# Looks 22 units ahead instead of 24, and the row maxima turned in the seventh pair instead of the sixth

## The edit

The looks run 22 units ahead instead of 24, so the last look unit whose reduction precedes `row_maxima` falls at u = 10 of a step instead of u = 8. The turn is at the start of unit 12 (pair 6, the seventh) instead of unit 10. GpSimd does `minus_maxima` behind the second `read_chunk` and the third `fill_ends` of the step instead of ahead of them. Ahead of some chunk reads GpSimd also waits for a look of the slot's earlier use to have been read.

```diff
-            LOOK_AHEAD = 24
+            LOOK_AHEAD = 22
...
-            TURN_AT = 10
+            TURN_AT = 12
...
                     chunk = (step + BAND_STEPS) * NM + quarter - 3
+                    if chunk >= NM and (step <= 0 or quarter == 0) and chunk < G * NM:
+                        pool.wait_ge(s_seen, cnt(i, HG * UNITS, HG * (4 * (chunk - NM) + 1)))
+                        pool.sem_inc(s_passed, 1)
                     if 0 <= chunk < G * NM:
                         read_bands(i, chunk)
...
                     fill_ends(i, step, 1)
-                    if 0 <= step + 1 < G:
-                        minus_maxima(i, step)
                     read_chunk(i, step, 1)
                     if step == -2:
                         load_queries(pool, 0, 2)
                     fill_ends(i, step, 2)
+                    if 0 <= step + 1 < G:
+                        minus_maxima(i, step)
                     read_chunk(i, step, 2)
```

## What the kernel has to compute

```python
qh, kh, vh = heads(x @ in_proj_weight.T + in_proj_bias)
qh = qh / math.sqrt(d)
scores = einsum('bhid,bhjd->bhij', qh, kh)
rel = clip(pos[None, :] - pos[:, None], -64, 64) + 64
bias = take_along_axis(einsum('bhid,rd->bhir', qh, rel_pe), rel, axis=-1)
attn = softmax(scores + bias, axis=-1)
x = layernorm(x + einsum('bhij,bhjd->bhid', attn, vh) @ out_w.T + out_b)
h = gelu(x @ bw1.T + b1)          # bw = mean(|w|) * sign(w), by rows
x = layernorm(x + h @ bw2.T + b2)
```

## The kernel as it stood

| what | before |
|---|---|
| median of 3 runs | 2361.8 us (2358.59 to 2363.89) |
| the profiled execution's own time | 2361.56 us |
| its span in the trace | 2359.6 us |
| PE busy | 2227.5 us, 94% |
| DVE busy | 1739.1 us, 74% |
| ACT busy | 1573.1 us, 67% |
| POOL busy | 1085.8 us, 46% |
| first and last of 7 turns between 1000 and 1200 us | 1021.3 and 1183.0 us |

### One profiled run, no edit

The page is one execution under the profiler, slowest core; times in us unless marked ns, Lnnn a source line. Parts: engine busy times, 40 slices in busy tenths (PEclk is TensorE's granted clock), DMA queues, the critical chain, the costliest instruction groups (busy, mean ns, idle before and its releaser), DMA issues. The chain is left out here.

```text
span 2359.6 us, 47824 instructions
## 1 busy us (share of the span) xinstructions
PE 2227.5 (94%) x14580; PEld 1261.9 (53%) x14580; DVE 1739.1 (74%) x3447; ACT 1573.1 (67%) x2192; POOL 1085.8 (46%) x1803
## 2 busy tenths in 40 slices
PE   8996899999999999999999999999999998899997
PEld 5563444444444444444444444444444443688886
DVE  4443777777777777777777777777777772788885
ACT  3433377777777777777777777777777776466766
POOL 1001444554445544455445545454554431567663
PEclk9998599999999999999999999999999999899999
DMA  9997777777777777777777677777777752333421
GB/s 305 400 352 265 204 208 202 210 214 211 206 207 208 208 213 209 210 203 208 212 209 212 201 208 215 209 208 202 210 213 209 209 178 73 100 102 111 111 65 45
DMA packets 334570, 468.55 MB, mean 199 GB/s; under 512 B 89797, under 2 KB 262550, under 8 KB 334486
## 3 DMA queue, kind: packets, MB, share of 16 engines
q0 software_dynamic: 120960, 215.78, 33.9%
q1 hardware_dynamic: 204358, 243.32, 32.7%
q10 hardware_dynamic: 9168, 8.52, 1.1%
HBM read 244.73 MB, written 221.25 MB: 197 GB/s over the span
## 5 line engine op out<-in xcount | busy, mean ns | idle before, releaser
L933 ACT ACTIVATE probs<-weigh_ps 128x1024 f32<-128x1024 f32 x1024 | 1048.9, 1025 | 471.8 <-PE weigh_ps L1100 468.0
L985 DVE CUSTOM_DVE_ANT_1 ring_ps<-ring_ps,band_all 128x512 f32<-128x512 f32 x1008 | 681.0, 716 | 263.8 <-PE ring_ps L1061 263.6
L1061 PE MATMUL ring_ps<-keys,queries 48*128 48x512 f32 x2048 | 827.1, 468 | 40.1 <-DVE partial_max L974 14.0
L1100 PE MATMUL weigh_ps<-queries,keys 50*128 50x512 f32 (+3 forms) x2688 | 751.0, 385 | 1.3 <-ACT probs L933 0.6
L974 DVE TENSOR_REDUCE partial_max<-ring_ps 128x2 f32<-128x1024 f32 x512 | 627.7, 1226 | 112.3 <-PE ring_ps L1061 80.8
L1061 PEld LDWEIGHTS ring_ps<-keys,queries 48*128 48x128 f32 x2048 | 370.7, 187 | 524.7 <-issue 398.9
L1117 PE MATMUL sum_ps<-probs,values 128*32 128x512 f32 x4096 | 546.6, 605 | 0.1
L839 POOL COPY carried<-carried 128x252 f32<-128x252 f32 x430 | 159.3, 396 | 568.2 <-ACT carried L922 568.2
L1085 PE MATMUL weigh_ps<-ident,band_all 128*128 128x128 f32 x2048 | 363.2, 290 | 19.3 <-ACT carried L922 16.5
L1100 PEld LDWEIGHTS weigh_ps<-queries,keys 50*128 50x128 f32 x2688 | 356.3, 186 | 14.9 <-ACT probs L933 9.5
L1085 PEld LDWEIGHTS weigh_ps<-ident,band_all 128*128 128x128 f32 x2048 | 213.6, 141 | 249.9 <-ACT probs L933 104.6
(11 more groups left out here) (119 smaller groups left out, 1857.3 us busy)
## 6 DMA issues: line engine op xcount, KB each, us to landing
band_scr<-carried SPq DMA_DIRECT2D x256, 512.0 KB, 4.8
band_all<-band_scr POOLq DMA_DIRECT2D x128, 512.0 KB, 5.4
band_all<-band_scr POOLq DMA_DIRECT2D x128, 256.0 KB, 4.4
keys<-k_scr POOLq DMA_DIRECT2D x128, 240.0 KB, 8.1
k_scr<-k_parts SPq DMA_DIRECT2D x16, 1792.0 KB, 9.8
q_scr<-q_parts SPq DMA_DIRECT2D x16, 1024.0 KB, 10.4
queries<-q_scr POOLq DMA_DIRECT2D x128, 128.0 KB, 3.8
o_scr<-weighted_s SPq DMA_DIRECT2D x64, 256.0 KB, 7.6
```

The source lines that it names most:

```text
L933: nc.scalar.activation(probs[:, u % PROBS], weigh_ps[weigh_of["scores", at]][:], ACT.Exp).then_inc(s_pr, 1)
L985: nc.vector.tensor_tensor_reduce(out=both, in0=both, in1=bias, scale=1.0, scalar=LOWEST, op0=ALU.add, op1=ALU.max, accum_out=partial_max[: ...
L1061: nc.tensor.matmul(dst, query_rows(c, h, ROWS, tile * P, (tile + 1) * P), key_rows(c, h, ROWS, c0, c0 + 512), start=True, stop=True, tile_ ...
L1100: last = nc.tensor.matmul(weigh_ps[weigh_of["scores", at]][:, h, e0 * P:e1 * P], key_rows(c, h, QROWS, k0, k0 + P), query_rows(c, h, QROWS ...
```

## Timing with the edit

The kernel now needs 2.2% more time.

The change makes the kernel slower: 2412.2 us (median of 4 runs) against 2361.9 us, a ratio of 1.0215 with a 95% interval of 1.0202 to 1.0228, 50.3 us.

The account below looks back on a forecast made before the run. The prediction took TensorE to bound the steady attention. It summed 2361.8 us, plus 64 x 0.7 = 45 us of waits at the turns, minus 2 us at the ends, to 2405 us, range 2368 to 2428.

Parts of the forecast that it names:

- TensorE is the bound, so a wait is paid at each step: Steady attention: TensorE, busy 586.59 of 600 us, is the bound; whatever makes it wait is paid once a step, 64 times.
- The fill would come first and hold the turn by 0.83 us, 0.8 us more than before: At the turn: GpSimd subtracts only after pair 5's band copy and fill; TensorE waits some 0.83 us, 0.8 more than now.
- A little is given back, 0.1 us a step: In each step VectorE and ScalarE catch up while TensorE waits, giving back an estimated 0.1 us.
- The two ends would save 2 us: At the two ends, two look-only and two weighing-only units merge into two full ones, saving 2 us in all.
- The way to the other side, the fill over before the row maxima arrive,: Pair 5's copy and fill end before row maxima arrive; no wait added, about 2358 us; faster by over 0.2%: 0.10.
- The new wait of GpSimd passes at once: On GpSimd: the new waits for looks already read should pass at once.

Follow-up runs that it names:

- the longer fill: The changed kernel with the third fill's GpSimd copies made a second time, into a tile nothing reads, ahead of the subtractions: 2487.65 us, ratio 1.0535.

## Review

### Why the prediction was right, and which of its terms were not

The prediction was 2405 us, slower; measured were 2412.2 us. Once in each step TensorE transposes the negated row maxima, here called the turn, between two look products; GpSimd negates and splits the maxima for it. **The main cause is GpSimd's program order.** GpSimd fills the ends of the bands of the pair ahead of the turn before it negates and splits the row maxima, and TensorE, which takes its work in order and is the bound of the attention stage, stands for it at every turn: 63.2 us in 62 waits, against 0.3 us before. With the subtractions put back ahead of that fill, and all else of the change kept, the kernel took 2364.5 us, 1.0021 times the time before instead of 1.0215: 0.0194 x 2361 = 46 of the 50 us. With the looks 24 units ahead but the fill still in front it took 2409.67 us, so the order alone, without the shorter look-ahead, carries the loss. The shorter look-ahead adds a little: with the subtractions first, the kernel took 2364.5 us with the looks 22 units ahead and 2358.51 us with 24.

- **TensorE is the bound, so a wait is paid at each step.** Held. Its busy time in 600 us of the steady attention fell from 586.59 to 565.36 at an unchanged granted clock, and what it lost stands in its waits at the turn.
- **The fill would come first and hold the turn by 0.83 us, 0.8 us more than before.** The mechanism held, the size was low: 1.02 us. The sum took the end of the pair ahead of the turn from the trace before, where that pair still began with a turn: its last look ended 0.81 us after the band copy that releases the fill (1104.93 to 1105.74). Without the turn in the pair the last look ends 0.59 us after the copy (1099.35 to 1099.94), so TensorE is at the turn 0.2 us earlier in relation to the fill. A pair from which an operation is taken away isn't the pair in the trace.
- **A little is given back, 0.1 us a step.** Too low as well: 1.02 us of wait, 0.03 us of it there before, made the turns only 0.71 us further apart, so 0.28 us came back. A part is seen in the turn's own pair: from the turn to the band transposes of the next pair there are 3.31 us after (1100.97 to 1104.28) and 3.55 before (1102.12 to 1105.67). Before, ScalarE copied the turned maxima at 1103.04, 0.9 us behind the turn's start, and the second look had to wait for that copy; after, ScalarE stood ready and copied 0.3 us behind it. The two errors have opposite signs, which is why 0.7 us a step came out as 0.71. That the sum fitted is partly luck.
- **The two ends would save 2 us.** This step missed. The units themselves are saved: two look-only units (2.9 us, from VectorE's reduction at 242.14 to the one two units on, at 245.03) and two weighing-only units (TensorE's last weighted-sum product starts 29.1 us behind the last turn instead of 31.8, so 2.7 us) give way to two full ones (2 x 26.95 / 16 = 3.4 us), 2.2 us less in all. But VectorE's first look needs the first bands back from DRAM. Its wait for them before,

```profile
DVE partial_max L974 <- DMA band_all<-band_scr: 20.5, 1, 20.5
```

and after,

```profile
DVE partial_max L977 <- DMA band_all<-band_scr: 22.5, 1, 22.5
```

is 2 us longer. Its first reduction starts 22.2 us behind TensorE's first band product (219.98 to 242.14) and not 20.2 us (217.22 to 237.39); the other profiled kernels show 22.3 us with the looks 22 units ahead and 20.2 with 24, so these 2.0 us, which the prediction put at nothing, come with the shorter look-ahead. With it one more pair of bands is made ahead of the first look, and SyncE issues the write of that band chunk 15.1 us behind the first band product instead of 23.7 us, soon after GpSimd issues the first two reads at 14.4; these land 5.0 and 6.8 us after their issue instead of 3.6 and 4.9. That the write holds them up was not tried by itself. The kernel is 4.7 us later at its first turn, at which it doesn't wait yet: the other 2.8 us stand ahead of the first band product. Behind the last turn it is no faster (396.6 and 396.9 us), as the layers behind the attention took 3.0 us longer. The change leaves the code of both stretches as it was, and with the subtractions put back first the first band product came at 217.20 us; why they took longer in this execution stays open. None of the 7 us by which the forecast was short lies in the steps: 45 us were forecast there, and 44.6 measured.
- **The way to the other side, the fill over before the row maxima arrive,** didn't happen: the row maxima were ready at 1099.46, when the fill had not yet begun (1099.52). Its 2358 us held some 2 us for the earlier chunk read that nothing priced: 2361.8 - 2 is 2360.
- **The new wait of GpSimd passes at once.** Held as far as the time goes: with it, the later turn and the earlier chunk read, but looks 24 ahead and the subtractions first, the kernel took 2358.51 us, 0.9992 times the time before (0.9982 to 1.0002).

A wait at the turn isn't lost from its first tenth on. With the subtractions first, TensorE waits 0.35 us at each turn, 22.1 us in all, and the turns are 0.08 us further apart than with the looks also back at 24 units ahead, where there is no wait: without it, the second look behind the turn has to wait for ScalarE's copy of the turned maxima instead, and that copy comes no later with the wait (1.18 us behind the end of the look ahead of the turn, 1.20 without). The next 0.68 us, up to the 1.03 us of the changed kernel, put the turns 0.67 us further apart. Only what goes beyond that slack is paid in full.

### What to carry to other kernels

When an engine with slack serves the bound engine at one place of each step, look at what stands ahead of that service in its program order and at the event that releases it: here 0.74 us of off-path copies, released by the same pair that the bound engine was finishing, cost 46 us over 64 steps though GpSimd was busy 45% of the time. Put the hand-over first and the fill behind it. When you price a moved operation, take the rows of a pair that doesn't hold it, and compare when the two chains meet, not only how long each is.

### What was not expected of the hardware

TensorE's granted clock fell after short waits inside an otherwise full stream. With the longer fill, a wait of 1.71 us in a step of 28.3 us brought it to 0.53 and 0.61 in the two stretches from 1081 to 1085 us, and so in about every second step, at 1.3 us each time: about 39 us of that kernel's loss, an estimate from the distances of its turns. Why it fell behind one turn and not behind the next, with the same wait, stays open. The Trainium skill (TensorE: Matmul & The Clock Gate, "A second HAM failure mode: psum-queue depth-cycling") tells of short idle times between groups of products that send the clock to and fro between half and full; this trace agrees, with one idle time a step, spent in a wait for GpSimd.

In the trace of the changed kernel, with its wait of 1.03 us, it happened once in the steady part. Stretches behind an ordinary turn, at 1128.6, and behind the turn at 1156.4:

```profile
1130.00:1132.00 2.00, 1.87 (x17) 0.65 (x14) 1.23 (x1) 1.30 (x2) 1.46 (x3) 1.00 0.81 226
1158.00:1160.00 2.00, 2.00 (x10) 0.34 (x8) 1.23 (x1) 1.21 (x2) 1.92 (x3) 0.50 0.46 118
1160.00:1162.00 2.00, 2.00 (x11) 1.18 (x11) 1.33 (x4) 1.03 (x1) 0.00 (x0) 0.65 0.46 148
```

The distance to the next turn was 29.0 us there and 27.6 to 28.0 us at all others between the second turn and the sixty-second. So in the changed kernel the clock is worth about 1.3 of the 50 us; with the longer fill, and a wait 0.68 us longer, it was about as large a cost as the wait's own growth (39 and 41 us). Where TensorE waited 0.35 us at the turn (the subtractions first) or hardly at all (the kernel before, and the subtractions first with the looks 24 units ahead), the granted clock fell nowhere between 300 and 1990 us; with the looks 24 units ahead and the fill still in front, a wait of 1.03 us again, it fell twice there.
